# Late weights of an audio tower kernel: loads issued from SP inside the head loop in place of ACT in the preparation

## Chip, cores and metric
One core of one Trainium2 chip. The metric is the device time of the program in microseconds, the median of several runs. Engines: PE (TensorE), DVE (VectorE), ACT (ScalarE), POOL (GpSimd) and SP (SyncE); DMA transfers are issued here by SP and ACT, each into a queue of its own.

## What is computed
The input x is (8, 64, 256) float32. The reference, cut to what matters:

```
h = conv1d(x, 9 taps, 64 -> 128 channels) + bias, transposed     # (8, 256, 128)
h = h + fourier_attention(layernorm(h))        # 8 heads of 16, score = prod_d sin(R(q-k)) / (q-k)
h = h + expert_ffn0(layernorm(h))              # one of 16 experts for each of the 8 batches
h = h + attention1(layernorm(h))               # 8 heads of 64, softmax, plus residual
h = h + moe1(layernorm(h))                     # top 2 of 8 experts, 128 -> 256 -> 128
```

The Fourier attention: for each head and each pair of query and key, `s_d = sin(R*(q_d - k_d)) / (q_d - k_d)` over the 16 dimensions, `a = (prod_d s_d)**4`, normalised over the keys, times v, projected with w_proj and b_proj.

## The kernel before
**Tiling.** There are 8 batches of 256 tokens and 8 heads in each, so 64 heads of layer 0. A head is done in two units of 128 keys, 128 units in all. In a unit PE makes all differences q - k by matmuls with 10 rows (line 1269; the operands of a head are k_op and q_op, which hold q and k split into three bf16 pieces), in eight chunks named d0, n0, dA, nA, dB, nB, dC, nC: d chunks are denominators, n chunks become sines. A chunk is two matmuls into one pair of PSUM banks. ACT copies d0 (line 625) and takes the sines (lines 632 and 638), DVE multiplies chunk by chunk (918 and 925) and takes reciprocals (932), POOL folds the products (423 to 458), and PE multiplies the finished weights with v (1281).

**Order.** Each engine's program is written out by hand, and engines meet only at semaphores. The head loop runs over u from -4 to 147; unit u finishes its chunks dB, dC, nB and nC and starts unit u+1 (d0, n0, dA, nA). Into its gaps a function `side` of each engine puts the work on other batches: convolution, layer norm and projection of the batch ahead, output projection (`project_o`), gate (`gate`, `gate_logits`) and expert of the batch behind. After the head loop come attention of layer 1 (eight batches of softmax attention) and its mixture of experts; they use the late weights wq1, wk1, wv1, wo1, gate1, w1, b1, w2 and b2.

**Preparation.** For batch 0 there is nothing to hide behind. POOL clears buffers (354 to 365), x and the convolution's weights come from SP (line 284 and 278), PE convolves (1151 and 1154), ACT copies the result to h (`keep_h`, 511), DVE takes moments (784, 790), POOL makes the scale (376 to 389), ACT normalises (517), PE turns and projects q, k and v (1167 to 1180), and ACT, POOL and DVE split them into pieces (545 to 551, 395, 401, 796, 802).

**SP's stream.** SP issues x of batch 0, the convolution's weights, 16 loads of constant rows into the four operand buffers (line 296) and x of batches 1 to 3. Then for each batch: store six pieces of q and k to DRAM as they are made (`store_piece`, lines 304 and 306), wait until they are there, and load the operands of its eight heads (`load_operands`, eight DMAs a head, lines 317 and 320). There are four operand buffers (NOP = 4), so a head i of 4 or more waits until all chunks of head i - 4 are filled. After head 7 of a batch comes x of the batch four ahead.

**ACT's stream.** It begins with 21 loads: `ident`, `r_col`, `w_qk_sb` and `w_v_sb` (semaphore s_w2, line 476), then 17 loads of late weights on the semaphore s_late. Only then come ACT's first waits and `keep_h(0)`:

```
            act.wait_ge(consts_set, 5)
            act.wait_ge(s_rpow, 4)
...
            act.wait_ge(v_set, 1)
            keep_h(0)
```

DVE waits for s_late ahead of its head loop, after it has reduced the arguments of batch 0, and PE waits for it ahead of its own head loop. Nothing else waits for it.

Of the kernel before, what the change touches and what calls it, by code (L numbers as in the profile page):

```python
# [15 lines left out]
P = 128  # L16
# [13 lines left out]
NOP = 4  # L30
# [16 lines left out]
E1, F1 = 8, 256  # L47
# [13 lines left out]
def build(nc, x, conv_w, conv_b, w_qk, w_v, w_proj, b_proj, param_r, gate0_w, gate0_b, exp0_w, exp0_b,  # L61
          wq1, wk1, wv1, wo1, gate1_w, gate1_b, w1, b1, w2, b2, q_rows, ident_in, out):
    with ExitStack() as ctx:
        def sb(name, shape, dt=F32):
            return ctx.enter_context(nc.sbuf_tensor(name, shape, dt))

        def sem(name):
            return ctx.enter_context(nc.semaphore(name))
# [15 lines left out]
        w_proj_sb = sb("w_proj_sb", [P, C])  # L84
        b_proj_sb = sb("b_proj_sb", [1, C])
        gate0_w_sb = sb("gate0_w_sb", [P, E0])
        gate0_b_sb = sb("gate0_b_sb", [1, E0])
        wq1_sb = sb("wq1_sb", [P, INNER])
        wk1_sb = sb("wk1_sb", [P, INNER])
        wv1_sb = sb("wv1_sb", [P, INNER])  # L90
        wo1_sb = sb("wo1_sb", [P, INNER // P, C])
        gate1_w_sb = sb("gate1_w_sb", [P, E1])
        gate1_b_sb = sb("gate1_b_sb", [P, E1])
        w1_sb = sb("w1_sb", [P, E1, F1])
        b1_sb = sb("b1_sb", [P, 2 * E1])
        w2_sb = sb("w2_sb", [P, 2 * E1, C])
        b2_sb = sb("b2_sb", [P, C])
# [4 lines left out]
        h = sb("h", [P, NT, C])  # L102
# [77 lines left out]
        s_late = sem("s_late")  # L180
# [86 lines left out]
        def wait(eng, s, value):  # L267

            if not isinstance(value, int) or value > 0:
                eng.wait_ge(s, value)  # L270

        nW = [0, 0, 0]
        block = ctx.enter_context(nc.Block())

        @block.sync
        def _(sp):
            def load(dst, src, s, k):
                sp.dma_start(dst, src).then_inc(s, 16)
                nW[k] += 16

            def load_x(b):
                j = b % NX
                wait(sp, conv_done, b - NX + 1)
                sp.dma_start(xs[j][0:CIN, PAD:PAD + L], x[b]).then_inc(x_in[j], 16)
                sp.dma_start(xs[j][CIN:P, PAD - 1:PAD - 1 + L], x[b]).then_inc(x_in[j], 16)

            sp.wait_ge(x_clear, NX)
            load_x(0)
            cw = conv_w[0:8].rearrange("(j two) c o -> two c j o", two=2)
            load(conv_w_sb[0:CIN, 0:4, :], cw[0], s_w, 0)  # L290
            load(conv_w_sb[CIN:P, 0:4, :], cw[1], s_w, 0)
            load(conv_w_sb[0:CIN, 4, :], conv_w[8], s_w, 0)
            load(conv_b_sb[:, :], conv_b.rearrange("(a n) -> a n", a=1), s_w, 0)
            for j in range(NOP):
                for t in range(4):
                    sp.dma_start(q_op[j][TILE * t:TILE * t + ROWS, :, :].rearrange("r e c t -> r (e c t)"),
                                 q_rows).then_inc(op_mask, 16)
            for b in range(1, NX):
                load_x(b)

            def store_piece(b, s, p):
                heads = slice(b * H, (b + 1) * H)
                sp.wait_ge(piece_made[s][p], b + 1)
                sp.dma_start(q_dram[s, p, heads].rearrange("g (d t) -> (g d) t", d=DH),
                             piece[s][p][:, 0, :]).then_inc(piece_out[s][p], 16)
                sp.dma_start(k_dram[s, p, heads].rearrange("g (d t) -> (g d) t", d=DH),
                             piece[s][p][:, 1, :]).then_inc(piece_out[s][p], 16)

            def load_operands(i):
                j = i % NOP  # L310
                if i >= NOP:
                    for c in CHUNKS:
                        sp.wait_ge(filled[c], 2 * (i - NOP) + 2)
                for s in range(2):
                    for t in range(2):
                        r = TILE * (2 * s + t)
                        sp.dma_start(k_op[j][r:r + KSIDE, :, :].rearrange("r c t -> r (c t)"),
                                     k_dram[s, :, i, t * DH * L // 2:(t + 1) * DH * L // 2].rearrange(
                                         "p (e n) -> p e n", e=2)).then_inc(op_in[j], 16)
                        sp.dma_start(q_op[j][r + KSIDE:r + KSIDE + NPIECE, :, :, :].rearrange("r e c t -> r (e c t)"),  # L320
                                     q_dram[s, :, i, t * DH * L // 2:(t + 1) * DH * L // 2]).then_inc(op_in[j], 16)

            def load_expert(b):
                j = b % 2
                sp.wait_ge(idx_made, b + 1)
                wait(sp, y_done, b - 1)
                e = sp.value_load(idx0[0:1, b, 0:1], min_val=0, max_val=E0 - 1)
                sp.dma_start(w_sel[j][:, :], exp0_w[bass.ds(e, 1)].rearrange("a d o -> (a d) o")).then_inc(g_in[j], 16)
                sp.dma_start(b_sel[j][:, :], exp0_b[bass.ds(e, 1), :]).then_inc(g_in[j], 16)

            sp.wait_ge(op_mask, 16 * 4 * NOP)
            sp.wait_ge(op_one, NOP)
            for b in range(B):
                for s, p in ((1, 0), (1, 1), (0, 0), (1, 2), (0, 1), (0, 2)):
                    store_piece(b, s, p)
                for s, p in ((1, 0), (0, 0), (1, 1), (1, 2), (0, 1), (0, 2)):
                    sp.wait_ge(piece_out[s][p], 32 * b + 32)
                for g in range(H):
                    load_operands(b * H + g)
                    if g == 2 and b >= 2:  # L340
                        load_expert(b - 2)
                if b + NX < B:
                    load_x(b + NX)
            load_expert(B - 2)
            load_expert(B - 1)

            sp.wait_ge(e_sum, 1)
            sp.dma_start(out.rearrange("b (u p) c -> p (b u) c", p=P), h[:, :, :]).then_inc(out_done, 16)
            sp.wait_ge(out_done, 16)
# [124 lines left out]
        def _(act):  # L474
            def load(dst, src, s, k):
                act.dma_start(dst, src).then_inc(s, 16)  # L476
                nW[k] += 16
# [1 line left out]
            load(r_col[:, :], param_r.rearrange("(a n) -> a n", a=1).to_broadcast([P, 1]), s_w2, 1)  # L479
            load(w_qk_sb[:, :], w_qk, s_w2, 1)  # L480
            load(w_v_sb[:, :], w_v, s_w2, 1)
            load(w_proj_sb[:, :], w_proj, s_late, 2)
            load(b_proj_sb[:, :], b_proj.rearrange("(a n) -> a n", a=1), s_late, 2)
            load(gate0_w_sb[:, :], gate0_w, s_late, 2)
            load(gate0_b_sb[:, :], gate0_b.rearrange("(a n) -> a n", a=1), s_late, 2)
            load(wq1_sb[:, :], wq1, s_late, 2)
            load(wk1_sb[:, :], wk1, s_late, 2)
            load(wv1_sb[:, :], wv1, s_late, 2)
            load(wo1_sb[:, :, :], wo1.rearrange("(k p) c -> p k c", p=P), s_late, 2)
            load(gate1_w_sb[:, :], gate1_w, s_late, 2)  # L490
            load(gate1_b_sb[:, :], gate1_b.rearrange("(a n) -> a n", a=1).to_broadcast([P, E1]), s_late, 2)
            load(w1_sb[:, :, :], w1.rearrange("e h f -> h e f"), s_late, 2)
            with nc.allow_non_contiguous_dma(reason="biases: 2048 single elements, once"):
                load(b1_sb[:, :], b1.rearrange("e (u p) -> p (e u)", p=P), s_late, 2)
            load(w2_sb[:, :, :], w2.rearrange("e (u p) h -> p (e u) h", p=P), s_late, 2)
            for t in range(4):
                load(b2_sb[32 * t:32 * t + E1, :], b2, s_late, 2)


            for s in (t8.copied, hid_ready):  # L500
                act.sem_inc(s, 1)
# [253 lines left out]
        def _(dve):  # L755
# [5 lines left out]
            for n in range(4):  # L761
                a = r_col[:, 0:1] if n == 0 else r_pow[:, n - 1:n]
# [61 lines left out]

            def gate_logits(b):

                dve.wait_ge(gate_done, b + 1)
                nc.vector.scalar_tensor_tensor(lg0[:, :], bank[SIDE][0:1, 0:E0], 1.0 / L, gate0_b_sb[:, :],
                                               ALU.mult, ALU.add).then_inc(lg_made, 1)
# [78 lines left out]
                aggregate("in", 0, u)  # L908
            reduce_args(0)
            clip_args(0)  # L910
            dve.wait_ge(s_late, nW[2])

            def times_num(u, c, before, scale=1.0):

# [226 lines left out]
        def _(pe):  # L1141
# [41 lines left out]

            def project_o(b, u):

                pe.wait_ge(nrm_t_made["o"], b + 1)
                pe.wait_ge(v_taken, 2 * min(b + 3, B))
                o = bank[SIDE][:, u * C:(u + 1) * C]
                nc.tensor.matmul(o, nrm_t["o"][:, u * P:(u + 1) * P], w_proj_sb[:, :], start=True, stop=False)
                nc.tensor.matmul(o, ones[0:1, :], b_proj_sb[:, :], start=False, stop=True).then_inc(proj_done, 1)  # L1190
# [66 lines left out]
            pe.wait_ge(v_taken, 2)  # L1257
            pe.wait_ge(op_one, NOP)
            pe.wait_ge(op_mask, 16 * 4 * NOP)
            pe.wait_ge(s_late, nW[2])  # L1260

            def fill(u, c, free, count):

# [273 lines left out]
```

## Time and profile before

| what | value |
| --- | --- |
| median of 3 runs | 1641.88 us (1637.57, 1641.88, 1642.3) |
| time of the profiled execution | 1637.84 us |
| its span | 1636.1 us |
| mean granted TensorE clock | 0.983 |
| busy: PE, DVE, ACT, POOL | 72%, 77%, 62%, 64% of the span |

A row of the profile names the line of the kernel, the engine, the operation and tiles as out<-in. PE is matmuls, PEld weight loads, and ACTq or SPq the instructions with which ACT or SP issue a DMA. In a timeline a row begins with its start and its length in us, merges instructions of one kind (x4), and ends with the idle time of the engine before it and what released it. The buffer numbers are left out of names, so w1_sb and w2_sb are both w_sb, and b1_sb and b2_sb both b_sb.

### The profile page before, as it was taken

The page shows a single profiled execution, that of the slowest core. Times are in us where ns is not written, and L with a number is a line of the kernel's source. Part 1 is how long each engine was busy: PE and PEld are TensorE (multiplying, and loading weights), DVE is VectorE, ACT ScalarE, POOL GpSimd, SP SyncE. Part 2 cuts the span into 40 slices and gives each one's busy share as a digit, 9 for nine tenths or more (in the row PEclk, how much of TensorE's full clock was granted, in tenths as well). Part 3 has the DMA queues.
Part 4 walks back from the last instruction along what each step waited for, and adds up shares of the span by engine and source line. Part 5 has one row for each costly group of instructions (what it writes and reads, how often), then busy time and mean ns, then how long its engine had stood idle before and what let it go on. Part 6 is the DMA issues. An engine that isn't in the chain of part 4 may idle for free.

```text
span 1636.1 us, 18749 instructions
## 1 busy us (share of the span) xinstructions
PE 1169.8 (72%) x5140; PEld 587.0 (36%) x5140; DVE 1254.6 (77%) x1690; ACT 1008.5 (62%) x1463; POOL 1042.6 (64%) x757
## 2 busy tenths in 40 slices
PE   3466676767667676666766666666549999996998
PEld 2122222322222232222223221212236767674776
DVE  0699999889989988998999899899725556554332
ACT  1577777777777777767777777777523333342333
POOL 3399999988998999899899889899910000000000
PEclk9999999999999999999999999999998999995999
DMA  5000000000000000000000000000000000000000
GB/s 135 19 8 24 8 8 22 11 9 13 20 8 8 22 11 9 12 18 8 8 19 11 10 15 15 9 5 3 2 2 1 1 0 0 0 1 0 1 0 26
DMA packets 29019, 20.66 MB, mean 13 GB/s; under 512 B 6524, under 2 KB 25574, under 8 KB 28934
## 3 DMA queue, kind: packets, MB, share of 16 engines
q1 hardware_dynamic: 23122, 16.17, 3.7%
q10 hardware_dynamic: 5812, 3.52, 0.9%
q8 instruction: 33, 0.54, 0.1%
q14 instruction: 52, 0.43, 0.1%
HBM read 12.33 MB, written 7.34 MB: 12 GB/s over the span
## 4 chain that ended last, share of the span: by engine, by line
PE 42%; DVE 26%; issue 19%; ACT 6%; POOL 5%; ACTq 1%; DVEq 0%; SPq 0%; DMA 0%; POOLq 0%
DVE num L918 15%; PE pair L1269 10%; DVE rec_pair L932 5%; PE pair L1345 5%; PE pair L1281 4%; PE pair L1473 4%; PE pair L1464 3%; PE pair L1363 3%; PE pair L1352 3%; ACT den L625 2%; PE pair L1151 2%; PE pair L1330 2%; DVE den L925 2%; ACT pair L638 2%; ACTq L476 1%
## 5 line engine op out<-in xcount | busy, mean ns | idle before, releaser
L1269 PE MATMUL pair<-q_op,k_op 10*128 10x512 bf16 x2048 | 534.6, 603 | 387.2 <-DVE num L918 312.6
L925 DVE SCALAR_TENSOR_TENSOR den<-pair,den 128x1024 f32<-128x1024 f32 x384 | 462.1, 1218 | 59.4 <-PE pair L1269 56.4
L638 ACT ACTIVATE pair<-pair 128x1024 f32<-128x1024 f32 x384 | 381.5, 1006 | 139.2 <-PE pair L1269 138.2
L918 DVE SCALAR_TENSOR_TENSOR num<-pair,num 128x1024 f32<-128x1024 f32 x384 | 443.2, 1201 | 25.5 <-ACT pair L638 25.5
L1269 PEld LDWEIGHTS pair<-q_op,k_op 10*128 10x128 bf16 x2048 | 97.3, 100 | 745.8 <-DVE num L918 428.9
L625 ACT ACTIVATE den<-pair 128x1024 f32<-128x1024 f32 x128 | 131.2, 1025 | 129.5 <-PE pair L1269 129.5
L445 POOL TENSOR_TENSOR eight<-eight 128x1024 f32<-128x1024 f32 x64 | 150.4, 2349 | 69.2 <-ACT eight L644 69.2
L423 POOL TENSOR_TENSOR eight<-den 128x1024 f32<-128x1024 f32 x64 | 150.8, 2356 | 9.4 <-DVE den L925 9.4
L423 POOL TENSOR_TENSOR eight<-num 128x1024 f32<-128x1024 f32 x64 | 154.3, 2411 | 2.0 <-DVE num L918 2.0
L454 POOL TENSOR_TENSOR eight<-eight 128x1024 f32<-128x1024 f32 x64 | 150.8, 2356 | 0.0
L1281 PEld LDWEIGHTS pair<-v_ext,weight 128*128 128x128 f32 x512 | 118.5, 322 | 73.5 <-issue 60.7
L632 ACT ACTIVATE num<-pair 128x1024 f32<-128x1024 f32 x128 | 131.2, 1025 | 18.6 <-PE pair L1269 10.7
L1281 PE MATMUL pair<-v_ext,weight 128*128 128x17 f32 x512 | 132.1, 380 | 12.0 <-ACT weight L657 12.0
L716 ACT ACTIVATE prob<-pair,neg_max 128x256 f32<-128x256 f32 x128 | 60.8, 475 | 125.9 <-DVE neg_max L983 125.9
L932 DVE RECIPROCAL rec_pair<-den_pair 128x128 f32<-128x128 f32 x128 | 120.7, 943 | 5.2 <-POOL den_pair L452 5.1
L983 DVE TENSOR_REDUCE neg_max<-pair 128x1 f32<-128x256 f32 x128 | 54.1, 423 | 85.8 <-PE pair L1345 85.2
L1119 DVE SCALAR_TENSOR_TENSOR h<-pair,eight,h 128x128 f32 (+1 forms) x128 | 36.3, 345 | 81.3 <-PE pair L1473 81.0
L751 ACT ACTIVATE hid<-pair,b_sb 128x512 f32<-128x512 f32 x64 | 44.0, 688 | 79.5 <-PE pair L1464 76.7
L1345 PE MATMUL pair<-num 64*128 64x256 f32 x256 | 90.5, 437 | 0.9 <-DVE den L979 0.9
L423 POOL TENSOR_TENSOR den_f<-eight 128x512 f32<-128x512 f32 x64 | 81.7, 1276 | 5.0
L430 POOL TENSOR_TENSOR ratio<-num_x,rec_pair 128x512 f32<-128x512 f32 x64 | 81.3, 1270 | 5.0
L458 POOL TENSOR_TENSOR num_x<-num_f,den_f 128x512 f32<-128x512 f32 x64 | 81.2, 1270 | 5.0
(191 smaller groups left out, 1662.9 us busy)
## 6 DMA issues: line engine op xcount, KB each, us to landing
k_op<-k_pieces SPq DMA_DIRECT2D x256, 12.0 KB
q_op<-q_pieces SPq DMA_DIRECT2D x256, 12.0 KB
q_pieces<-piece SPq DMA_DIRECT2D x48, 64.0 KB, 1.5
k_pieces<-piece SPq DMA_DIRECT2D x48, 64.0 KB, 1.6
xs<-in_x SPq DMA_DIRECT2D x16, 64.0 KB, 3.2
w_sb<-in_w ACTq DMA_DIRECT2D x1, 1024.0 KB
out<-h SPq DMA_DIRECT2D x1, 1024.0 KB, 5.1
q_op<-in_q_rows SPq DMA_DIRECT2D x16, 40.0 KB
```

The costliest lines, as they stand in the source:

```text
L423: return nc.gpsimd.tensor_tensor(dst, src[:, :, 0:n], src[:, :, n:2 * n], ALU.mult)
L445: nc.gpsimd.tensor_tensor(den8, den8, scale_f, ALU.mult).then_inc(den_scaled, 1)
L454: nc.gpsimd.tensor_tensor(num8, num8, scale_f, ALU.mult).then_inc(num_scaled, 1)
L625: nc.scalar.activation(den[u // 2 % 2][:, u % 2, :], pair[PAIR["d0"]][:, :], ACT.Copy, scale=LANE_SCALE).then_inc(act_done["d0"], 1)
L632: nc.scalar.activation(num[u // 2 % 2][:, u % 2, :], pair[PAIR["n0"]][:, :], ACT.Sin).then_inc(act_done["n0"], 1)
L638: nc.scalar.activation(a[:, :], a[:, :], ACT.Sin).then_inc(act_done[c], 1)
L918: nc.vector.scalar_tensor_tensor(n, pair[PAIR[c]][:, :], scale, n, ALU.mult, ALU.mult).then_inc(taken[c], 1)
L925: nc.vector.scalar_tensor_tensor(d, pair[PAIR[c]][:, :], 1.0, d, ALU.mult, ALU.mult).then_inc(taken[c], 1)
L932: nc.vector.reciprocal(rec_pair[:, cols], den_pair[:, cols]).then_inc(rec_done, 1)
L1269: mm = nc.tensor.matmul(a[:, t * 512:(t + 1) * 512], k_op[j][r:r + ROWS, lane, par * P:(par + 1) * P], q_op[j][r:r + ROWS, :, lane, :], st ...
L1281: mm = nc.tensor.matmul(bank[ATTEND][:, t * (DH + 1):(t + 1) * (DH + 1)], weight4[i % 2][:, kt, t * P:(t + 1) * P], v_ext[:, i, kt, :], st ...
L1345: nc.tensor.matmul(bank[4 + m % 2][:, 0:L], q1[z][r:r + D1, g // 2, u * P:(u + 1) * P], k1[z][r:r + D1, g // 2, :], start=True, stop=True) ...
```

## The change
The 17 loads of late weights leave ACT's stream and become a function of SP's stream, called once, in batch 0 after the operands of head 3. The waits for s_late leave the places ahead of the head loops of DVE and PE and stand in DVE's `gate_logits` and PE's `project_o`, both for batch 0 alone.

```diff
@@ SP
+            def load_late_weights():
+
+                load(w_proj_sb[:, :], w_proj, s_late, 2)
+                load(b_proj_sb[:, :], b_proj.rearrange("(a n) -> a n", a=1), s_late, 2)
+                load(gate0_w_sb[:, :], gate0_w, s_late, 2)
+                load(gate0_b_sb[:, :], gate0_b.rearrange("(a n) -> a n", a=1), s_late, 2)
+                load(wq1_sb[:, :], wq1, s_late, 2)
+                load(wk1_sb[:, :], wk1, s_late, 2)
+                load(wv1_sb[:, :], wv1, s_late, 2)
+                load(wo1_sb[:, :, :], wo1.rearrange("(k p) c -> p k c", p=P), s_late, 2)
+                load(gate1_w_sb[:, :], gate1_w, s_late, 2)
+                load(gate1_b_sb[:, :], gate1_b.rearrange("(a n) -> a n", a=1).to_broadcast([P, E1]), s_late, 2)
+                load(w1_sb[:, :, :], w1.rearrange("e h f -> h e f"), s_late, 2)
+                with nc.allow_non_contiguous_dma(reason="biases: 2048 single elements, once"):
+                    load(b1_sb[:, :], b1.rearrange("e (u p) -> p (e u)", p=P), s_late, 2)
+                load(w2_sb[:, :, :], w2.rearrange("e (u p) h -> p (e u) h", p=P), s_late, 2)
+                for t in range(4):
+                    load(b2_sb[32 * t:32 * t + E1, :], b2, s_late, 2)
+
...
                 for g in range(H):
                     load_operands(b * H + g)
+                    if b == 0 and g == NOP - 1:
+                        load_late_weights()
@@ ACT
             load(w_v_sb[:, :], w_v, s_w2, 1)
-            load(w_proj_sb[:, :], w_proj, s_late, 2)
...
-            for t in range(4):
-                load(b2_sb[32 * t:32 * t + E1, :], b2, s_late, 2)
@@ DVE
             def gate_logits(b):
 
+                if b == 0:
+                    dve.wait_ge(s_late, nW[2])
                 dve.wait_ge(gate_done, b + 1)
...
             clip_args(0)
-            dve.wait_ge(s_late, nW[2])
@@ PE
             def project_o(b, u):
 
+                if b == 0 and u == 0:
+                    pe.wait_ge(s_late, nW[2])
...
             pe.wait_ge(op_mask, 16 * 4 * NOP)
-            pe.wait_ge(s_late, nW[2])
```

## Rows read from the trace of the kernel before
**Rows 1.** The page, chain that ended last, shares by engine.
```profile
PE 42%; DVE 26%; issue 19%; ACT 6%; POOL 5%; ACTq 1%; DVEq 0%; SPq 0%; DMA 0%; POOLq 0%
```
**Rows 2.** The chain in order of time, 0 to 80 us: start, us, what.
```profile
9.96 11.23 ACTq L476
...
25.39 0.38 ACT h L511
```
**Rows 3.** The timeline of ACT, 0 to 44 us: first and last late loads.
```profile
2.60 0.58 ACTq L476 DMA_DIRECT2D w_proj_sb<-in_w_proj  x1
...
21.22 2.56 ACTq L476 DMA_DIRECT2D b_sb<-in_b  x4
```
**Rows 4.** The timeline, 0 to 75 us, PE alone.
```profile
9.01 2.77 PE L1151 MATMUL pair<-conv_w_sb,xs 128*128 128x128 f32 x10 [9.01 <-DMA conv_b_sb<-in_conv_b]
...
15.16 0.79 PE L1154 MATMUL pair<-conv_b_sb,ones 1*128 1x128 f32 x2
...
49.92 0.61 PE L1269 MATMUL pair<-q_op,k_op 10*128 10x512 bf16 x4 [6.37 <-DMA q_op<-q_pieces]
```
**Rows 5.** The timeline of SP's queue, 0 to 75 us.
```profile
5.12 0.46 SPq L278 DMA_DIRECT2D conv_b_sb<-in_conv_b  x1
5.63 7.40 SPq L296 DMA_DIRECT2D q_op<-in_q_rows  x16
...
34.94 0.38 SPq L304 DMA_DIRECT2D q_pieces<-piece  x1
...
41.80 0.43 SPq L306 DMA_DIRECT2D k_pieces<-piece  x1
...
63.23 0.25 SPq L320 DMA_DIRECT2D q_op<-q_pieces  x1
...
73.67 0.44 SPq L320 DMA_DIRECT2D q_op<-q_pieces  x1
```
**Rows 6.** Busy time by stretch: us, PE, PEld, DVE, ACT, POOL, PEclk, DMA share, GB/s.
```profile
60.00:70.00 10.00, 5.86 (x22) 1.06 (x22) 9.74 (x10) 8.16 (x10) 1.43 (x1) 1.00 0.05 13
```
**Rows 7.** The timeline of POOL: the clearing of v_ext.
```profile
5.62 1.92 POOL L363 MEMSET v_ext<- 128x2176 f32 x1
```
**Rows 8.** The timeline at layer 1's square root, ACT.
```profile
1206.67 1.28 ACT L227 ACT_TABLE_LOAD   x1
...
1214.55 0.22 ACT L227 ACTIVATE ln<-ln 128x16 f32<-128x16 f32 x1 [6.59 <-DVE ln L216]
```
**Rows 9.** Busy time by stretches of 2.5 us, columns as in rows 6.
```profile
5.00:7.50 2.50, 0.00 (x0) 0.00 (x0) 0.56 (x4) 0.00 (x0) 2.50 (x3) 1.00 0.93 255
...
15.00:17.50 2.50, 0.95 (x4) 0.49 (x2) 0.00 (x0) 0.00 (x0) 0.00 (x0) 1.00 1.17 181
...
20.00:22.50 2.50, 0.00 (x0) 0.00 (x0) 0.00 (x0) 0.00 (x0) 0.00 (x0) 1.00 0.71 113
...
27.50:30.00 2.50, 0.00 (x0) 0.00 (x0) 0.00 (x0) 0.76 (x2) 1.30 (x7) 1.00 0.00 0
```
**Rows 10.** DMA issues: KB each, us from issue to landing.
```profile
ident<-in_ident_in ACTq DMA_DIRECT2D x1, 64.0 KB, 1.8
w_v_sb<-in_w_v ACTq DMA_DIRECT2D x1, 64.0 KB, 2.8
```
**Rows 11.** Instructions of line 1189: ns min/median/max, first and last start.
```profile
L1189 PE MATMUL pair<-w_proj_sb,nrm_t_o x32: 421/492/582, 260.3 to 1198.1; 128*128 128x128 f32 x32
```
**Rows 12.** Line 1269 alone from 45 to 111 us, then the timeline.
```profile
45.00:111.00 66.00, 30.62 (x122) 5.39 (x122) 1.00 0.04 11
...
111.23 0.61 PE L1269 MATMUL pair<-q_op,k_op 10*128 10x512 bf16 x2 [0.61 <-DVE num L918]
```
**Rows 13.** The timeline of PE: convolution of batch 1.
```profile
36.59 2.80 PE L1151 MATMUL pair<-conv_w_sb,xs 128*128 128x128 f32 x10 [1.14 <-ACT v_ext L538]
```
**Rows 14.** Busy time by stretches of 20 us, columns as in rows 6.
```profile
1220.00:1240.00 20.00, 18.04 (x60) 11.56 (x59) 7.57 (x19) 6.37 (x17) 0.00 (x0) 0.73 0.00 1
...
1480.00:1500.00 20.00, 12.47 (x48) 10.29 (x48) 8.83 (x39) 6.08 (x17) 0.00 (x0) 0.50 0.00 0
```

More of the change, by code:

```diff
@@ L481, in _ @@
             load(w_v_sb[:, :], w_v, s_w2, 1)
-            load(w_proj_sb[:, :], w_proj, s_late, 2)
[L483 to L495, printed above, removed]
-            for t in range(4):
-                load(b2_sb[32 * t:32 * t + E1, :], b2, s_late, 2)
             for s in (t8.copied, hid_ready):
```

## The prediction
> **What bounds the kernel now.** I read the page's chain first [rows 1]: PE (42%), DVE and "issue" carry the span, most of it in the attention loop of layer 0 and the stages behind it, whose computation the change leaves alone. The change works in the first 80 us, so the chain of that stretch comes next [rows 2]. It runs through ACT's queue line by line; the longest piece is one DMA issue, 9.96 to 21.19, and the first computation on it is ACT's copy of h at 25.39. The reader is to see that nobody computes on that chain until ACT has handed out its last load.
>
> ACT's own timeline shows why [rows 3]: the four early loads are issued first, the late ones from 2.60 to 23.78 (21.2 us, 17 issues and a shape move; 11.23 us of it is w2 alone [rows 2], directly behind b1's 2048 single elements). Only then come the table load and the copy of h. PE finished the convolution at 15.95 [rows 4], so the copy's input lay ready for 9.4 us. DVE's first moments wait for that copy, and POOL's layer norm waits for DVE. From the copy on, everything up to the first product hangs in a chain with SP in it: first piece stored at 34.94, last by 42.23, then the operands of head 0 and the first fill at 49.92 [rows 4, 5]. Then the head loop starts, with DVE busy 9.74 of 10 us [rows 6]; it is a stream that begins when head 0 arrives, so I expect a shift of its start to travel to the end.
>
> **The change part by part.**
>
> *Removed from ACT: 17 issues and one shape move, 21.2 us.* What replaces them as ACT's last condition for the copy of h? The waits ahead of it are constants, r_pow (four tiny DVE products once w_v is down, before v_ext is cleared), POOL's clearing of v_ext, and conv_done. v_ext is cleared at 7.54 [rows 7]. So conv_done is late next, at 15.95 if nothing else moves: 25.39 - 15.95 = 9.44 us. Does the 1.28 us table load fall behind the wait? At layer 1's square root the table load ran at 1206.67 and its instruction only at 1214.55, when DVE was ready [rows 8], so the load stands ahead of the wait and is hidden. Were it not, the gain would be 8.2 us.
>
> *The convolution itself may start earlier.* Its first matmul waited until 9.01 for conv_b, issued at 5.12, so 3.9 us to landing [rows 4, 5]. The sixteen DMA engines were 0.93 busy then [rows 9], much of it late weights. With them away the nearest rows are w_v, issued in company, 2.8 us, and ident, issued first, 1.8 us [rows 10]. Landing between 6.9 and 9.0: gain 0 to 2.1 us. I take w_v's, being also behind two loads of the same queue: 1.1 us. A loss isn't in reach, because nothing is added to either queue before 9.0.
>
> *The rest of the first batch's preparation moves along.* It needs from DMA only the q rows (issued by 13.03) and x of batch 1 (issued directly behind them) [rows 5]; the first store moves from 34.94 to about 24.4. Before, engines were busy until before 27.5 [rows 9]; without the late weights (3.2 MB by their shapes) the q rows are down before that store. I charge nothing; cover about 7 us.
>
> *The two waits taken away (DVE and PE on s_late ahead of the loop) cost nothing now.* Engines are idle from 27.5 on [rows 9], while PE's first fill waits to 49.92 for operands. The two put in cost one wait instruction each, once: first needed at 260.3, by the projection [rows 11], the gate logits later still, while the weights are down by about 80. Zero; cover over 170 us.
>
> *Added to SP: the same 17 issues, behind head 3's operands.* Head 3's last issue ends at 63.48, about 53.0 after the shift. The stream's cost on SP's queue is not in this trace. Bounds: 10.0 us if w2 issues as fast as its neighbours (21.2 less 11.2); some 28 us if all 3.2 MB go at the slowest slice's 113 GB/s [rows 9]. I take ACT's 21.2, the same descriptors in the same order. Queued behind it on SP are head 4's operands (before: issued by 74.11), later head 5's, then x and the pieces of batch 1. SP is free again at 74.2; eight issues take 4.9 (head 3's and head 0's took as long), landing about 1.5: about 80.5, by the upper bound 87. When are they wanted? A unit of the loop has 16 matmuls and the first head's lead 8, so dB of unit 7 is number 121 and 122 and head 4's first fill is 123: 122 have begun by 111, and that pair stands at 111.23 [rows 12]. After the shift that is 100.7. The stream is hidden with 20 us to spare (13 at the upper bound). Head 5 is wanted another 16 us later, the pieces of batch 1 are stored only after head 7's operands. So nothing for SP.
>
> *Contention.* The late weights land between about 53 and 77, beside running DVE, ACT and POOL. The nearest row: ten convolution matmuls took 2.77 us at 9.01, among the full traffic, and 2.80 us at 36.59, after it [rows 4, 13]. No slowdown there, but nothing shows DVE at 1024 columns under load. Bounds: a gain is excluded, as nothing gets faster by traffic beside it; above, 2.4 us, a tenth of the 24 us, which is my choice and no row's. I take 0, the row's side.
>
> **Sum.** 9.4 + 1.1 + 0 + 0 = 10.5 us off (8.2 to 11.5 by the bounds, less 2.4 if the loop is slowed). The profiled execution took 1637.84 us, 1.7 more than its span, and stands 4.0 us under the median of the three runs (1641.88; they span 1637.57 to 1642.3). Against its own time the sum gives 1627.3; against the median 1631.4. What differs between runs of one kernel the trace can't say; TensorE's granted clock is a candidate: it averages 0.73 of full speed in 1220:1240 and is 0.50, the lower of its two levels (1.2 of 2.4 GHz), throughout 1480:1500, where PE is busy 12.5 of 20 us [rows 14]. A shift by 10 us need not meet these stretches alike, so I put the result between the two: 1629.
>
> One rule speaks against counting the issues at all, and nothing above rests on it: the Trainium skill, "DMA: Bandwidth & Descriptors", section "Issuing engines are not separate DMA queues", says that issuing from several engines saves only the sequencer's time to start a DMA, usually small beside the DMA itself, since all run on the same 16 engines. By it most of the 21.2 us would be no gain, the sum would be near 0. Here ACT's rows show one issue of 11.23 us, which is not small, and an engine that had work waiting; by them the rule's "usually" does not hold.
>
> **Rivals.**
>
> *1. The preparation is bound by the sixteen engines, not by ACT's queue.* For: their share is 0.71 to 1.17 in the slices shown up to 22.5 [rows 9], and SP waits for q rows before any store. If the q rows came only at about 24.4 + 9, the gain would vanish: about 1640. Against: the late weights are most of that traffic and leave with the change. 0.04. The Trainium skill's rule named above comes to the same time by way of small issue costs.
>
> *2. The gain arrives in the first 50 us and is partly given back*: late weights beside a saturated DVE (2.4 us at my bound), or longer low clock at the two stage entries. Low-clock time is about 11 us in 1220:1240 and 20 in 1480:1500 (share of full speed missing, doubled, as the low level is half). Ten more us of it where PE is the bound cost 5. That gives 1632 to 1637, or up to 1640 together. 0.15, a third of it above 1637.
>
> *3. Slower: head 4's operands come late.* SP is one queue; if the stream with its single elements and w2 holds it longer than 41 us (21.2 plus the 20 spare), every us beyond stalls PE at head 4's first fill one for one. To be slower than before by 0.3% it needs 41 + 10.5 + 5 = about 57 us: 1647 and up. For: w2's issue showed that a queue can stand for 11 us. Against: on ACT the whole took 21.2 us with q rows, conv weights and x beside it. 0.03.
>
> *4. The change doesn't do what it says*, for example the copy of h waits for something the trace hides behind ACT's issues: 1638 to 1642. 0.03.
>
> **How the numbers follow.** Forecast 0.75, rivals as given. The range: low end from the lowest run (1637.57) less 11.5, and 4 us of clock luck, 1622; high end from the highest (1642.3) less 8.2, and 4 us of clock, 1638; this holds the forecast and most of rival 2. This kernel's runs can tell 0.3%, 4.9 us, from no change: faster means under 1637.0. Faster 0.87 (forecast, and rival 2 below 1637), same 0.09 (rest of 2, rivals 1 and 4), slower 0.04 (rival 3 and what a run can stray).
>
> **What would show each step.** ACT's table load by about 8 us and its copy of h at 14 to 16; conv_b landing before 9.0; the first store at about 24.4 and the first fill at about 39.4; on SP some 21 us of loads from about 53, then head 4's operands without PE waiting for them at about 101; the loop's end and PE's later stages shifted by the same 10 us. I am wrong if the copy starts near 25, if PE idles on op_in of head 4, or if the shift at 120 us is 10 and at 1200 less than 7.

## The result and the profile after

The changed kernel takes 1631.24 us in the median of 6 runs (1620.75 to 1632.18), the kernel before 1642.09 in 6 runs beside it (1637.57 to 1643.99): a ratio of 0.9934, 95% interval 0.9906 to 0.9962, or 10.9 us less. The profiled execution took 1632.10 us with a span of 1630.3, only 5.8 under the span before. Where the difference between 10 and 5.8 us went is the second half of this section.

The timeline of ACT and PE in the first 16 us of the changed kernel (line 1156 was 1151, 515 was 511):

```profile
7.12 2.77 PE L1156 MATMUL pair<-conv_w_sb,xs 128*128 128x128 f32 x10 [7.12 <-DMA conv_b_sb<-in_conv_b]
...
13.27 0.79 PE L1159 MATMUL pair<-conv_b_sb,ones 1*128 1x128 f32 x2
...
14.16 1.28 ACT L515 ACT_TABLE_LOAD   x1 [14.16 <-PE pair L1159]
...
15.46 0.37 ACT L515 COPY h<-pair 128x256 f32<-128x256 f32 x1
```

Against [rows 2, 4]: conv_b landed 1.9 us earlier, the convolution ended at 14.06 in place of 15.95, and the copy of h came 1.4 us behind it in place of 9.4. Together 25.39 - 15.46 = 9.9 us. The 1.4 us are a table load that stands *behind* the wait for the convolution; its own row names PE as what it waited for.

SP's queue in the changed kernel, the answers to [rows 5]: the first store, the last issue of head 3, then of the late stream its first issue, b1, w2 and the four loads of b2, and head 4's last.

```profile
25.00 0.37 SPq L304 DMA_DIRECT2D q_pieces<-piece  x1
...
53.28 0.24 SPq L320 DMA_DIRECT2D q_op<-q_pieces  x1
53.58 0.37 SPq L278 DMA_DIRECT2D w_proj_sb<-in_w_proj  x1
...
59.49 1.06 SPq L278 DMA_DIRECT2D b_sb<-in_b  x1
60.77 6.46 SPq L278 DMA_DIRECT2D w_sb<-in_w  x1
67.27 2.65 SPq L278 DMA_DIRECT2D b_sb<-in_b  x4
...
74.74 0.45 SPq L320 DMA_DIRECT2D q_op<-q_pieces  x1
```

The late stream holds SP from 53.58 to 69.92, 16.3 us where ACT was held 21.2, with w2 again the longest issue. Head 4's operands are issued by 75.19. PE comes to them at 101.20 and waits for nothing but DVE, as at 111.23 before [rows 12]:

```profile
101.20 0.61 PE L1275 MATMUL pair<-q_op,k_op 10*128 10x512 bf16 x2 [0.61 <-DVE num L923]
```

The head loop didn't feel the 3.2 MB that now land beside it. Busy time by stretch (us, PE, PEld, DVE, ACT, POOL, PEclk, DMA share, GB/s), two stretches of the changed kernel and one of the kernel before:

```profile
50.00:60.00 10.00, 5.88 (x22) 1.06 (x22) 9.74 (x10) 8.15 (x10) 1.45 (x1) 1.00 0.34 89
60.00:70.00 10.00, 5.88 (x24) 1.24 (x22) 9.14 (x9) 6.97 (x8) 6.75 (x4) 1.00 0.78 196
```
```profile
70.00:80.00 10.00, 5.88 (x24) 1.25 (x22) 9.14 (x9) 6.97 (x8) 6.74 (x4) 1.00 0.04 11
```

The first is the stretch that ran 10 us later before, at a DMA share of 0.05 [rows 6]: DVE is busy 9.74 us in ten instructions both times. The second and the third are such a pair too, 9.14 us of DVE in nine instructions at a DMA share of 0.78 and of 0.04. To the end of layer 0 the shift stays whole. The last statistics of layer 0 start at 1213.2 before and 1203.2 after, in the view of the instructions that make the statistics ("359.6 to 1213.2" are the starts of the first and the last of a row). Kernel before, then kernel after:

```profile
L862 DVE BATCH_NORM_STATS2 stats<-h x16: 235/274/294, 359.6 to 1213.2; 128x6 f32<-128x128 f32 x16
L1011 DVE BATCH_NORM_STATS2 stats<-h x16: 293/294/295, 1260.4 to 1478.3; - x12, 128x6 f32<-128x128 f32 x4
```
```profile
L868 DVE BATCH_NORM_STATS2 stats<-h x16: 235/273/294, 349.5 to 1203.2; 128x6 f32<-128x128 f32 x16
L1016 DVE BATCH_NORM_STATS2 stats<-h x16: 293/294/295, 1254.5 to 1472.4; - x12, 128x6 f32<-128x128 f32 x4
```

From the last of layer 0 to the first of layer 1 (call it the entry) it is 47.2 us before and 51.3 after; from there to the end of the span 375.7 and 375.8. So the 4.1 us that this pair of profiles hides were all given back in the entry. The granted clock there, four stretches of the changed kernel, then the one of the kernel before that follows on [rows 14]:

```profile
1210.00:1220.00 10.00, 8.04 (x27) 4.43 (x26) 4.50 (x11) 3.66 (x9) 0.00 (x0) 0.88 0.00 0
1220.00:1230.00 10.00, 10.00 (x33) 6.71 (x33) 3.08 (x8) 2.61 (x9) 0.00 (x0) 0.50 0.01 2
1230.00:1240.00 10.00, 10.00 (x31) 7.04 (x31) 2.85 (x7) 2.29 (x7) 0.00 (x0) 0.50 0.00 1
1240.00:1250.00 10.00, 10.00 (x46) 5.94 (x46) 4.70 (x13) 3.14 (x9) 0.00 (x0) 0.92 0.00 0
```
```profile
1240.00:1250.00 10.00, 10.00 (x47) 7.03 (x46) 3.65 (x9) 3.45 (x10) 0.00 (x0) 0.85 0.00 1
```

A share of 0.5 is the lower level throughout, so 2.4 + 20 + 1.6 = 24 us were spent at it. Before [rows 14], 1220:1240 at 0.73 makes 11, and the 10 us behind it, at 0.85, 3 more: 14. Ten us more at half speed, with PE busy, go with an entry 4.1 us longer.

### The profile page after: what moved, and what is told of

It is laid out like the page before. It is cut to its first block, busy times and chain, and to the rows that moved or that the text cites. A ratio compares the mean times of both kernels' runs of the same rounds, so it can differ in the third digit from the quotient of the medians.

```text
span 1630.3 us, 18750 instructions
## 1 busy us (share of the span) xinstructions
PE 1173.8 (72%) x5140; PEld 589.5 (36%) x5140; DVE 1255.2 (77%) x1690; ACT 1007.7 (62%) x1462; POOL 1042.7 (64%) x757
## 4 chain that ended last, share of the span: by engine, by line
PE 43%; DVE 26%; issue 19%; ACT 6%; POOL 5%; SPq 1%; DMA 0%; DVEq 0%; ACTq 0%; POOLq 0%
DVE num L923 15%; PE pair L1275 10%; DVE rec_pair L937 5%; PE pair L1351 5%; PE pair L1479 4%; PE pair L1287 4%; PE pair L1470 3%; PE pair L1369 3%; PE pair L1358 3%; ACT den L629 2%; PE pair L1156 2%; PE pair L1336 2%; DVE den L930 2%; ACT pair L642 2%; PE pair L1390 1%
```

## The experiments

Eleven kernels. Five of them (the first four and b1 last) were executed once, so the stage marks of the profile decide there, and not the time. The marks are: the copy of h, the first fill of head 0, the last statistics of layer 0, and the length of the entry; the last column is the span.

```
                          copy of h  first fill  last L0 stats  entry  span
before                      25.39      49.92       1213.2       47.2   1636.1
after                       15.46      39.90       1203.2       51.3   1630.3
big loads on ACT            19.11      43.57       1206.9       40.2   1622.8
late loads before stores    15.27      43.60       1206.8       47.2   1629.7
late loads behind head 0    15.22      39.74       1209.9       40.2   1625.9
three passes                15.45      39.92       1214.5       47.0   1639.0
before, b1 last             24.36      48.91       1212.2       47.0   1634.8
after + table ahead         14.09      38.59       1201.9       53.2   1630.8
... + fillers everywhere    13.93      38.52       1216.2       47.4   1639.4
before + fillers in gaps    25.42      49.89       1211.0       48.0   1634.6
after + fillers in gaps     15.29      39.71       1200.9       38.7   1615.4
table + fillers in gaps     14.06      38.61       1200.3       38.8   1615.0
table + fillers, both       13.93      38.47       1199.8       38.8   1618.7
```

**Queue or engines: the big loads back on ACT.**

```diff
             load(w_v_sb[:, :], w_v, s_w2, 1)
+            load(wq1_sb[:, :], wq1, s_late, 2)
+            load(wk1_sb[:, :], wk1, s_late, 2)
+            load(wv1_sb[:, :], wv1, s_late, 2)
+            load(wo1_sb[:, :, :], wo1.rearrange("(k p) c -> p k c", p=P), s_late, 2)
+            load(w1_sb[:, :, :], w1.rearrange("e h f -> h e f"), s_late, 2)
```
(and these five out of SP's late function)

> Five of the largest late weights (wq1, wk1, wv1, wo1, w1: 2 MB) go back to ACT's queue ahead of the copy of h, the other twelve stay on SP behind head 3. Theory (the queue was the holder): ACT has handed out nine loads by about 5 us, so the copy of h follows the convolution as in the changed kernel; the 2 MB beside the convolution's weights cost the landing of conv_b 0 to 1.9 us (7.12 to 9.0), so the copy stands at 15.5 to 17.3 and the first fill at 39.9 to 41.8. Rival (the sixteen DMA engines were the holder): with most of the early traffic back the copy or the first store is late again, first fill beyond 45.

ACT and PE of this kernel, and the engines while it waited (columns as above):

```profile
10.78 1.62 PE L1156 MATMUL pair<-conv_w_sb,xs 128*128 128x128 f32 x6 [10.78 <-DMA conv_b_sb<-in_conv_b]
```
```profile
5.22 0.69 ACTq L492 DMA_DIRECT2D w_sb<-in_w  x1
17.82 1.28 ACT L515 ACT_TABLE_LOAD   x1 [17.82 <-PE pair L1159]
19.11 0.37 ACT L515 COPY h<-pair 128x256 f32<-128x256 f32 x1
```
```profile
7.50:10.00 2.50, 0.00 (x0) 0.00 (x0) 0.00 (x0) 0.00 (x0) 0.53 (x3) 1.00 1.08 311
10.00:12.50 2.50, 1.72 (x8) 1.75 (x8) 0.00 (x0) 0.00 (x0) 0.00 (x0) 1.00 1.12 262
```

ACT is free at 5.91, and its table load starts when the convolution ends, though the sixteen DMA engines are full. So the queue, not the sixteen engines, kept the copy from following the convolution. But the engines do set when the convolution starts: conv_b landed at 10.78, 3.7 us later than in the changed kernel and 1.8 later than before. The price of traffic was 3.7 us where I had expected 1.9 at most; the five large loads follow each other without the small ones between, which may be why. So the copy (19.11) and the first fill (43.57) came later than the theory said, and still before the rival's 45.

**The place in SP's stream: ahead of the first store, and behind head 0.** The call of `load_late_weights` moved ahead of SP's wait for the q rows in the one, and in the other:

```diff
-                    if b == 0 and g == NOP - 1:
+                    if b == 0 and g == 0:
                         load_late_weights()
```

> All 17 late loads on SP, but ahead of its wait for the q rows and the first store. Theory (the place in SP's stream matters, as SP issues in order): SP is held from about 15.3 for 16.3 us, the twelve stores follow at about 32 to 36.5 in place of 25.0 to 32.3, and the first fill moves from 39.9 to about 44.5; half of the gain is gone. Rival (any place off ACT will do): first fill at 40.

The first fill comes at 43.60, so 3.7 us of the gain are lost (4.6 expected): the first store left at 30.20 in place of 25.00. The mark at 1206.8 shows the same 3.6 at the end of layer 0.

> The 17 late loads on SP behind head 0's operands. Theory: head 1's operands are issued only from about 55 to 60, down at 61; PE wants them at about 53.7, so it stalls some 7.5 us there, head 2's first fill moves from 68.7 to about 76, and the gain of 10 shrinks to 2 or 3 us, with no recovery in the loop, as DVE is saturated. Rival (operands come by other DMA engines' slack and the loop catches up): a stall, but head 4's first fill within 2 us of 101 to 102.

PE of this kernel, where head 1 begins:

```profile
52.29 0.60 PE L1275 MATMUL pair<-q_op,k_op 10*128 10x512 bf16 x2 [0.52 <-DVE num L923]
60.53 0.61 PE L1275 MATMUL pair<-q_op,k_op 10*128 10x512 bf16 x4 [7.64 <-DMA q_op<-q_pieces]
```

PE idles 7.64 us for operands; the layer ends 6.7 us later than in the changed kernel. A stall at an operand is paid nearly in full 1150 us later.

**The slack behind head 3: three passes.**

```diff
                     if b == 0 and g == NOP - 1:
-                        load_late_weights()
+                        for n in range(3):
+                            wait(sp, s_late, nW[2])
+                            load_late_weights()
```

> Behind head 3, the 17 late loads are issued three times, each pass waiting until the one before has landed. Same results, three times the traffic and three times the time on SP. Theory (cover of about 25 us behind one pass): SP is held from 53.5 to about 109 to 112, head 4's operands are down at about 115 to 118, PE wanted them at 101 to 102 and stalls 14 to 17 us, which ends in the span one for one: some 4 to 7 us above the kernel before. Rival (SP's stream has more cover than that, or traffic beside the loop slows it): no stall at head 4, or fills before 101 already late.

```profile
99.99 0.61 PE L1277 MATMUL pair<-q_op,k_op 10*128 10x512 bf16 x2 [1.32 <-DVE num L925]
113.45 0.61 PE L1277 MATMUL pair<-q_op,k_op 10*128 10x512 bf16 x4 [12.85 <-DMA q_op<-q_pieces]
```

The third pass was issued by 106.64, so head 4's operands came late: fill at 113.45 for 101.20, layer 0 over at 1214.5, 11.3 us later than in the changed kernel and 1.3 later than before. That is somewhat less than expected, as a pass took 19.2 and 19.5 us including its landing and the last is not waited for. Until 100 us two passes and part of the third moved no fill (99.99 against 99.98). This is the stall of the prediction's rival 3. The cover is some 41 us (from 53.6 to 101.2, less 5.0 for head 4's own issues and 1.4 for their landing); one pass uses 16.3 of it, and three, which held SP for 53.1, exceed it by 12, as much as the fill is late.

**What holds w2's issue: b1 last, in the kernel before.** The load of b1 moved behind the four of b2.

> The kernel before, with b1 (2048 single elements) moved behind b2, so that w2 follows w1 directly on ACT's queue. Theory (w2's issue of 11.23 us is a wait behind b1's single elements): w2 issues in under 2 us, ACT's copy of h comes some 9 us earlier, near 16, as in the changed kernel, unless b1 itself holds the queue at the end. Rival (the queue holds only so much and was full of 2.2 MB by then): w2's issue stays above 7 us and the copy of h above 22.

The chain of waits of this kernel (start, us, what); 8.34 is w2, 9.43 the first b2, 22.35 b1:

```profile
8.34 1.06 ACTq L476
...
9.43 11.85 ACTq L476
...
22.35 0.40 ACTq L476
...
24.36 0.38 ACT h L511
```

Both expectations are half right: w2 goes out in 1.06 us, but the next issue, a load of 4 KB, takes 11.85, and the copy of h stands at 24.36. So a long issue does not need b1's single elements ahead of it. Nor are they enough: in the kernel with the big loads on ACT, SP issued w2 directly behind b1 as well, but without the five large loads (2 MB) ahead on its queue:

```profile
60.81 1.31 SPq L278 DMA_DIRECT2D w_sb<-in_w  x1
```

That is 1.31 us where the changed kernel took 6.46. The issue that is held is the one behind much that is pending, whatever its own size. What the limit counts (bytes, descriptors, loads) was not tried.

**The step that I had misread: the table load ahead.**

```diff
             act.wait_ge(consts_set, 5)
+            nc.scalar.copy(early[:, :], magic_col[:, :])
             act.wait_ge(s_rpow, 4)
```

> The changed kernel, plus one copy of two columns on ACT ahead of its waits for r_pow, v_ext and the convolution, so that the table load runs before them. Theory (the table load stood behind the wait for the convolution, 14.16 to 15.44): the copy of h starts at about 14.15 in place of 15.46, the first fill at about 38.6 in place of 39.9, and the span loses 1.3 us where the clock allows it to be seen. Rival (the load is made again at the copy of h, or something else is late just behind): first fill at 39.9.

The copy starts at 14.09, the first fill at 38.59, layer 0 ends at 1201.9: 1.3 us, as expected. The median time doesn't show it (1630.76 us against 1631.24, entry 53.2 us in its profile). Runs of equal mean clock agree with it: a span of 1624.9 against 1626.0 at 0.983, medians of 1628.9 against 1630.3 at 0.981. They can't prove it, since spans move by some 2 us for 0.001 of mean clock.

**The entry's clock: fillers on PE.** Fillers are matmuls whose results nobody uses. The first kernel has three in each of the last twelve units of the head loop and six before the entry; the later ones have 19, in gaps alone, as here:

```diff
+            def filler(n, b=2, cols=512):
+                for _ in range(n):
+                    nc.tensor.matmul(bank[b][:, 0:cols], ident[:, :], wq1_sb[:, 0:cols], start=True, stop=True)
...
+                filler({129: 4, 130: 4, 136: 4, 142: 3, 145: 4}.get(u, 0))
```

> The kernel with the table ahead, plus filler matmuls on PE (128x512, results unused) in the last units of the head loop and before layer 1's attention, where PE is about a third busy. Theory (4.1 us of the gain of 10 were given back in the profiled run because the granted clock fell at the entry to layer 1's attention, 24 us at the low level against 14 before): with PE busy through the entry the granted clock stays higher in the first 40 us of attention, its first h statistics come 4 to 9 us earlier against the start of the stage, and the span falls by 3 to 9 us. Rival (the clock doesn't follow PE's activity there): same clock row, the fillers delay the tail's chain by 0 to 3 us.

In its profile the clock stays at 1.00 through the whole entry, but a filler takes 0.9 us and there were far too many: layer 0 ends 14.3 us later than with the table ahead alone, and PE starts layer 1 behind 13.1 us of fillers. The median of 12 runs is 1645.85 us, ratio to before 1.0038 (1.0013 to 1.0063). Nor did the clock hold in every run: six have a mean clock of 0.987 or 0.989 and spans of 1639.4 to 1640.7, the other six 0.980 to 0.983 and 1647.5 to 1652.4. So the theory's clock held in half of the runs, and the saving in none.

> The kernel before, plus 19 filler matmuls (128x512, 0.9 us each, results unused) on PE, each group shorter than a gap in which PE waits in the last units of the head loop. Theory (all of the spread between runs sits in the entry to layer 1's attention, where the granted clock falls in some runs and not in others): the stretch from the last layer 0 statistics to the first of layer 1 takes 40 us in nearly every run, spans gather at 1628.5 to 1630 (+ up to 2 us if a filler is in the way), mean clock 0.989. Rival (the clock doesn't follow what PE does there): spans spread over 1628 to 1645 as without fillers.

> The changed kernel with the same 19 fillers. Theory (the change itself is worth 10.0 us at every clock history): spans gather at 1618.5 to 1620 (+ up to 2), and this kernel's median stands 9.5 to 10.5 us under that of the kernel before with fillers. Rival (part of the gain is lost for a reason that has to do with the shift): the two medians differ by less than 8.

The medians are 1628.14 us (7 runs) and 1617.81 us (6 runs), 10.3 us apart, as the theory has it. The clock seems kept in most runs, not in all, going by the two groups of spans, whose mean clocks differ too (0.985 or more against 0.980 in the first kernel, 0.984 or more against 0.974 in the second): spans of 1625.7 to 1626.4 in four of the seven and 1634.6 to 1635.2 in three; 1615.4 to 1616.7 in five of the six and 1633.9 in one. The best were about 3 us under what I had expected; the last section has what the rows show of that. The unchanged kernel beside them spread from 1629.4 to 1644.3.

> Table load ahead and the 19 fillers. Theory: 1.3 us below the changed kernel with fillers, span 1617.5 (+ up to 2), the fastest so far with one entry kept at full clock. Rival: as the changed kernel with fillers.

The median is 1617.34 us (1616.1 to 1631.16), ratio to before 0.9879 (0.984 to 0.9917), the lowest median of all. It is 0.5 us under the changed kernel with fillers, where 1.3 was expected, which six runs can't tell apart (layer 0 ends at 1200.3 against 1200.9). Two of its six runs (spans of 1626.4 and 1629.4, mean clock 0.978 and 0.975) did not keep the clock.

```diff
             project_out(2 * B - 1, B, False)
+            filler(3, 6)
...
                 for j in range(2):
+                    filler(1, 6, 256)
                     pe.wait_ge(t8.copied, it * 4 + 1)
...
                 for j in range(2):
+                    filler(1, 6, 128)
                     pe.wait_ge(t8.copied, it * 4 + (2 * (j + 1) + 1))
```

> As the one before, plus fillers at the second entry (three 128x512 ahead of the router, one of 256 or 128 columns ahead of each of its waits for ACT). Theory (the low clock from the router to the first experts slows PE's short chains by half there, and falls because PE is about half busy): the granted clock stays above 0.8 there and 5 to 10 us are saved, span 1608 to 1613. Rival (the chain there is made of waits between engines, and fillers lengthen it): clock up, but span the same or up to 4 us longer.

The median is 1618.93 us (1616.28 to 1620.99), ratio 0.9857 (0.9829 to 0.9884). The saving did not come. In the profile the low clock only moved: two stretches of 10 us stand at 0.50, now 10 us later, with some 34 us in all at the lower level in both kernels, and from the last statistics of layer 1 to the end it took 162.1 us in place of 157.9. The rival fits better: the run with the highest mean clock, 0.991, has a span of 1614.5, while the kernel with fillers at the first entry alone reached 1614.3 at 0.986. None of its six runs lost the first entry, which may be chance.

## Why the prediction was right, and where it wasn't

**ACT's queue was the holder.** Right, and shown from both sides: with ACT free at 5.9 us and the engines full the copy follows the convolution; with ACT held (b1 last) it doesn't. Rival 1 (the engines) falls. So does rival 4 (the copy waits for something hidden), as the copy came 9.9 us earlier.

**The table load.** Wrong. I read at layer 1's square root [rows 8] that a table load stands ahead of its wait and carried that over to the copy of h. There it stands behind, and 9.44 of the sum was 8.04. The row was of another place in the program, with one wait ahead of the instruction where this copy has two in a row; whether that is the reason was not tried. The prediction had kept this case as its lower bound (8.2).

**The convolution's start.** The mechanism was right, the size too small: 1.1 us taken, 1.89 measured, inside the 0 to 2.1 of the bounds. conv_b landed 2.0 us after its issue, nearer to ident's 1.8 than to w_v's 2.8 [rows 10]. The two misses, 1.4 too much and 0.8 too little, cancel in part, and that is luck: 8.04 + 1.89 = 9.93 against 10.5.

**The rest of the preparation.** Right: the first store came 9.94 us earlier, and SP waited for ACT's piece ahead of it, not for q rows; the first fill 10.02 earlier.

**SP's stream.** Right in that it is hidden. Its size was off: the 21.2 us were 16.3, though the same loads went out in the same order, and 14.4 to 16.3 in all six passes that SP issued in the changed kernel and three experiments. Why ACT's took longer is open; it ran beside the q rows, x and the convolution's weights. Head 4 came to PE at 101.20 (100.7 forecast). The three passes and the place behind head 0 show that rival 3, which did not occur in the changed kernel, is a real danger, and where it begins.

**Contention.** Zero, as taken: 9.14 us of DVE in equal stretches at a DMA share of 0.78 and of 0.04.

**The two waits on s_late.** Nothing shows of them; no mark moves at 260 us.

**The size in us.** 1629 was put between two anchors, and 1631.24 is what the median anchor gave (1631.4). That closeness is in part luck: the sum of the terms was 0.5 too large, and six runs of the changed kernel spread over 11.4 us. Rival 2's second half occurred in the profiled pair (4.1 us back through the clock) but not in the medians, which differ by 10.9. Runs of equal mean clock differ by 8.2 to 10.3 (medians where there are several): spans of 1629.3 and 1619.0 at 0.989, 1636.8 and 1628.6 at 0.984, 1635.9 and 1626.0 at 0.983, 1639.7 and 1630.3 at 0.981. The firm number is the 10.0 us by which every stage mark moved. That the clock separates runs of one kernel the prediction had called a candidate. The profiles bear it out: the entry takes 38.7 to 53.2 us, while the rest behind it takes 375.6 to 375.9 in eleven of the thirteen profiles (377.5 with three passes, 380.1 with fillers at both entries).

The rule of the Trainium skill, "DMA: Bandwidth & Descriptors", section "Issuing engines are not separate DMA queues", has two halves. That all issuers share the same engines, the trace bears out: 2 MB from ACT delayed SP's conv_b by 3.7 us. That the time to start a DMA is usually small beside it holds for most issues here (0.45 us for w_v, which landed 2.8 us after its issue), but not for the ones that decide: an issue of 4 KB took 11.85 us.

## What to carry to other kernels

Loads that nobody needs soon don't belong in the stream of an engine with work on the critical chain: once much is pending, issuing stalls that engine. Move them to a queue that only issues, and choose the place by who waits behind them there: behind head 3 they cost nothing, before the first store 3.7 us, behind head 0 6.7. Compare such a change by stage marks in the profile, because a stage entry can hide or add more than the change is worth: it took 40.2 to 53.2 us in profiles without fillers, and hid 4 us of 10 in this pair.

## What the runs showed of the hardware

In the profiles, nearly all of this kernel's spread comes from one entry of 40 to 53 us, in which PE goes from about a third busy (3.15 to 4.3 of 10 us) to fully busy. The entry's length follows the time at the lower clock level in it. Without fillers, with nearly equal PE work ahead:

| us at the lower level | entry, us | profiles |
| --- | --- | --- |
| 0 | 40.2 | big loads on ACT; late loads behind head 0 |
| 14 | 47.0 to 47.2 | before; late loads before stores; three passes; b1 last |
| 24 | 51.3 | after |
| 27 | 53.2 | after + table ahead |

So a us at the lower level costs about half a us. What decides whether the clock falls is open: the time of the start doesn't, as layers ending at 1206.9 and 1206.8 had entries of 40.2 and 47.2. With the 19 fillers in the gaps ahead of the entry the granted clock fell in the gaps (0.64 to 0.91 in stretches of 10 us) and, in three of four profiles, not in the entry. By their mean clock 19 of the 25 runs of these four kernels kept it. Of the kernel before, without fillers, 4 of 37 runs were under 1632 us, the others at 1637 and more.

The granted clock isn't all. The same matmuls at the start of layer 1, both in stretches shown at 1.00, in the kernel with the table ahead, without and then with fillers in the gaps:

```profile
1206.23 3.78 PE L1338 MATMUL pair<-norm_t,wq_sb 128*128 128x256 f32 x8 [0.46 <-ACT norm_t L699]
```
```profile
1204.46 1.99 PE L1343 MATMUL pair<-norm_t,wq_sb 128*128 128x256 f32 x8 [0.46 <-ACT norm_t L699]
```

Eight take 3.78 us against 1.99. In the first kernel PE had waited 4.13 us shortly before; in the second 3.7 us of dense fillers ran there. So here PE was slow after waiting although the record grants the full clock. What slows it the record doesn't show. It fits that layer 0 ended 1.6 to 2.3 us earlier with fillers, and that the entry fell to 38.7, below the 40.2 at full granted clock.
